# A decoder on one core: the root-mean-square norm taken from the layer norm's variance, base products of the last feed-forward issued ahead of its routing, and another order of the engines' work

## The edit

The root-mean-square norm's factor is worked out from the variance v of the layer norm before it: the normed values have mean 0 and mean square v / (v + LN_EPS), so both norms in one are (y - mean) * (v * (1 + RMS_EPS) + RMS_EPS * LN_EPS) ** -0.5. GpSimd makes this factor and its bias straight from `st[:, 8:10]`, ahead of l1_ln's own; c_xn on ScalarE applies them to `yb`, the sum that l1_ln reads as well, and writes to `gb`, from which c_xT reads. The step c_rms on ScalarE (square and sum) is gone. The base products of m_o are a TensorE step of their own, m_x, which takes the PSUM bank; m_o adds the experts' product to it. All tables but SP_ORDER are written anew.

```diff
-NORM_USE = {"l0": 1, "x0": 2, "f": 3, "l1": 4, "c_rms": 5, "c": 6, "m": 7}
+VAR_USE = {"l0": 1, "x0": 2, "f": 3, "l1": 4, "c_rms": 4, "c": 5, "m": 6}
+NORM_USE = {"l0": 1, "x0": 2, "f": 3, "c_rms": 4, "l1": 5, "c": 6, "m": 7}
...
+            by_bias = sorted(NORM_BY_ACT | {"c_rms"}, key=NORM_USE.get)
+
             def rstd(w, layer):
-                wait_use(pool, w, var_ready, NORM_USE[layer], 7)
-                of, eps = (12, RMS_EPS) if layer == "c_rms" else (9, LN_EPS)
-                nc.gpsimd.tensor_scalar(st[w.u][:, 10:11], st[w.u][:, of:of + 1], eps, None, ALU.add).then_inc(eps_added[w.u], 1)
+                wait_use(pool, w, var_ready, VAR_USE[layer], 6)
+
+                by, eps, held, factor = (1.0 + RMS_EPS, RMS_EPS * LN_EPS, 12, 14) if layer == "c_rms" else (1.0, LN_EPS, 10, 11)
+                nc.gpsimd.tensor_scalar(st[w.u][:, held:held + 1], st[w.u][:, 9:10], by, eps, ALU.mult, ALU.add).then_inc(eps_added[w.u], 1)
                 wait_use(pool, w, eps_added, NORM_USE[layer], 7)
-                by_root = nc.gpsimd.tensor_tensor(st[w.u][:, 11:12], st[w.u][:, 10:11], minus_half, ALU.pow)
-                if layer in NORM_BY_ACT:
+                by_root = nc.gpsimd.tensor_tensor(st[w.u][:, factor:factor + 1], st[w.u][:, held:held + 1], minus_half, ALU.pow)
+                if layer in by_bias:
                     by_root.then_inc(rstd_held[w.u], 1)
-                    pool.wait_ge(rstd_held[w.u], w.count(len(NORM_BY_ACT), sorted(NORM_BY_ACT, key=NORM_USE.get).index(layer) + 1))
-                    nc.gpsimd.tensor_scalar(st[w.u][:, 13:14], st[w.u][:, 8:9], st[w.u][:, 11:12], -1.0, ALU.mult, ALU.mult).then_inc(rstd_ready[w.u], 1)
+                    pool.wait_ge(rstd_held[w.u], w.count(len(by_bias), by_bias.index(layer) + 1))
+                    bias = 15 if layer == "c_rms" else 13
+                    nc.gpsimd.tensor_scalar(st[w.u][:, bias:bias + 1], st[w.u][:, 8:9], st[w.u][:, factor:factor + 1], -1.0, ALU.mult, ALU.mult).then_inc(rstd_ready[w.u], 1)
...
-                elif stage == "c_rms":
-                    wait_use(act, w, x_ready, X_USE["l1"], 6)
-                    nc.scalar.activation(yb[u][:, :], xs[u][:, :], ACT.Square, scale=float(D) ** -0.5, accum_out=st[u][:, 12:13]).then_inc(var_ready[u], 1)
                 elif stage == "c_xn":
                     wait_use(act, w, rstd_ready, NORM_USE["c_rms"], 7)
-                    nc.scalar.activation(yb[u][:, :], xs[u][:, :], ACT.Copy, scale=st[u][:, 11:12]).then_inc(xn_ready[u], 1)
+                    nc.scalar.activation(gb[u][:, :], yb[u][:, :], ACT.Identity, bias=st[u][:, 15:16], scale=st[u][:, 14:15]).then_inc(xn_ready[u], 1)
...
-                    residual(w, stage, xs[u][:, :])
+                    residual(w, "f_o" if stage == "f_o" else "m_x", xs[u][:, :])
...
-                    transpose2(w, stage, yb[u][:, :])
+                    transpose2(w, stage, gb[u][:, :])
...
+                elif stage == "m_x":
+                    if enters(PE_STEPS, w, stage, stage):
+                        wait_landed(pe, "w_m")
+                    wait_freed(pe, w, "m_xT")
+                    slot = wait_free(pe, w, stage)
+                    for k in range(KT):
+                        nc.tensor.matmul(at_bank(slot)[:, 0:D], xt[u][:, k, :], w_m[:, k, 0:D], start=(k == 0), stop=False, skip_group_check=True)
...
                 elif stage == "m_o":
                     wait_freed(pe, w, "m_b")
-                    slot = wait_free(pe, w, stage)
-                    for k in range(KT):
-                        nc.tensor.matmul(at_bank(slot)[:, 0:D], xt[u][:, k, :], w_m[:, k, 0:D], start=(k == 0), stop=False)
-                    nc.tensor.matmul(at_bank(slot)[:, 0:D], yb[u][:, 128:256], w_b[:, :], start=False, stop=True).then_inc(bank_full[slot], 1)
+                    slot = place(w, "m_x")
+                    nc.tensor.matmul(at_bank(slot)[:, 0:D], yb[u][:, 128:256], w_b[:, :], start=False, stop=True, skip_group_check=True).then_inc(bank_full[slot], 1)
```

Of the tables, the end of TensorE's, from l1_o of batch 15 on:

```diff
-l1_xT.15:4 l1_qkv.15:6*2 c_mx.14:4*2 c_P0.14:02*2 l1_P0.15:46 c_V0a.14:0*1 c_V0b.14 l1_V0a.15:1 l1_V0b.15 l1_o.15:4*2 m_b.12:5 m_b.13:2 m_o.13:5*2 m_o.12:4
-c_o.14:3 c_xT.15:2*3 c_qg.15:2*2 c_S0.15:60*3 m_xT.14:5 c_mx.15:4*9 m_a.14:5 c_P0.15:26 c_V0a.15:4*4 c_V0b.15 m_b.14:5 m_o.14:5*2 c_o.15:4 m_xT.15:0*12
-m_a.15:1*2 m_b.15:2*11 m_o.15:3*2
+c_mx.14:0*2 c_P0.14:64*2 l1_P0.15:02 c_V0a.14:6*1 c_V0b.14 l1_V0a.15:7 l1_V0b.15 m_b.13:0 l1_o.15:1*1 m_b.12:0 c_o.14:4 m_x.13:5 m_o.13 c_xT.15:4*3
+c_qg.15:2*2 m_x.12:3 c_S0.15:60 m_xT.14:2 m_x.14:2*2 m_a.14:5 m_o.12 c_mx.15:4 c_P0.15:60*2 c_V0a.15:4*4 c_V0b.15 m_b.14:3 m_o.14 c_o.15:3*4 m_xT.15:6*12
+m_a.15:7*2 m_x.15:6 m_b.15:7*8 m_o.15
```

More of the change, by code:

```diff
@@ L31 @@
[L31 to L66, removed]
@@ new lines @@
+l0_V0b.2 l0_S0.3:40 c_qg.0:3 f_xT.1:6 l0_V1a.2 l0_V1b.2 c_S0.0:40 f_gu0.1:6 f_gu1.1:3 l0_o.2:2 l0_S1.3:40 f_o.1:3 x0_S0.2:64 x0_S1.2:02 c_mx.0:6 l1_xT.1:7
+l1_qkv.1:6 c_P0.0:40 c_kv.2:2 c_V0a.0:3 c_V0b.0 l0_mx.3:6 l1_P0.1:40 x0_mx.2:7 x0_P0.2:26 c_o.0:4 l1_V0a.1:5 l1_V0b.1 x0_P1.2:20 l0_P0.3:64 l1_o.1:2 m_xT.0:3
+x0_V0.2:0 x0_V1.2 m_a.0:1 l0_P1.3:26 c_xT.1:0 l0_qkv.4:4 l0_V0a.3:0 l0_V0b.3 l0_V1a.3 l0_V1b.3 c_qg.1:1 f_xT.2:0 l0_S0.4:26 c_S0.1:40 f_gu0.2:2 f_gu1.2:6
+c_mx.1:7 l0_S1.4:40 l0_o.3:7 f_o.2:6 c_P0.1:24 x0_S0.3:06 l1_xT.2:2 c_V0a.1:3 c_V0b.1 x0_S1.3:40 l1_qkv.2:6 m_b.0:2 c_kv.3:3 m_x.0:2 m_o.0 x0_mx.3:4
@@ new lines @@
+l1_P0.2:06 x0_P0.3:42 c_o.1:0 l1_V0a.2:1 l1_V0b.2 x0_P1.3:46 l1_o.2:2 l0_mx.4:3 m_xT.1:1 x0_V0.3:0 x0_V1.3 l0_P0.4:46 l0_P1.4:20 c_xT.2:4 m_a.1:5 l0_qkv.5:6
+c_qg.2:4 l0_V0a.4:5 l0_V0b.4 c_S0.2:20 l0_V1a.4 l0_V1b.4 f_xT.3:4 l0_S0.5:62 f_gu0.3:4 f_gu1.3:0 l0_S1.5:62 l0_o.4:1 c_mx.2:0 f_o.3:4 c_P0.2:60 x0_S0.4:24
+c_V0a.2:6 l1_xT.3:7 x0_S1.4:02 c_V0b.2 l0_mx.5:7 l1_qkv.3:4 m_x.1:7 m_b.1:6 x0_mx.4:0 c_kv.4:1 m_o.1 l1_P0.3:24 x0_P0.4:06 c_o.2:2 l1_V0a.3:3 l1_V0b.3
+x0_P1.4:04 x0_V0.4:6 l1_o.3:7 l0_P0.5:20 l0_qkv.6:4 m_xT.2:7 x0_V1.4 l0_P1.5:20 m_a.2:7 c_xT.3:6 l0_V0a.5:4 l0_V0b.5 c_qg.3:5 l0_S0.6:20 l0_V1a.5 l0_V1b.5
@@ new lines @@
+f_xT.4:5 c_S0.3:62 f_gu0.4:4 f_gu1.4:0 l0_S1.6:62 l0_o.5:1 c_mx.3:0 f_o.4:4 c_P0.3:60 x0_S0.5:24 l1_xT.4:6 c_V0a.3:7 c_V0b.3 x0_S1.5:02 m_b.2:6 l1_qkv.4:4
+c_kv.5:7 m_x.2:6 m_o.2 x0_mx.5:0 l0_mx.6:1 l1_P0.4:24 x0_P0.5:06 c_o.3:2 l1_V0a.4:3 l1_V0b.4 x0_P1.5:04 l0_P0.6:62 l1_o.4:0 x0_V0.5:1 x0_V1.5 l0_qkv.7:4
+c_xT.4:0 m_xT.3:1 l0_P1.6:62 m_a.3:1 c_qg.4:0 l0_S0.7:46 l0_V0a.6:2 l0_V0b.6 l0_V1a.6 l0_V1b.6 f_xT.5:3 c_S0.4:04 f_gu0.5:6 f_gu1.5:3 l0_o.6:2 l0_S1.7:04
+c_mx.4:3 f_o.5:6 c_P0.4:20 x0_S0.6:46 l1_xT.5:2 c_V0a.4:3 c_V0b.4 x0_S1.6:04 l1_qkv.5:6 m_b.3:2 c_kv.6:3 m_x.3:2 m_o.3 l0_mx.7:0 x0_mx.6:1 l1_P0.5:46
@@ new lines @@
+x0_P0.6:02 c_o.4:4 l1_V0a.5:5 l1_V0b.5 x0_P1.6:06 l0_P0.7:24 l1_o.5:0 x0_V0.6:1 x0_V1.6 l0_qkv.8:6 l0_P1.7:20 m_xT.4:4 l0_V0a.7:5 l0_V0b.7 l0_V1a.7 c_xT.5:4
+l0_S0.8:62 l0_V1b.7 c_qg.5:4 m_a.4:5 f_xT.6:0 c_S0.5:62 f_gu0.6:0 f_gu1.6:4 l0_S1.8:62 l0_o.7:5 c_mx.5:4 f_o.6:0 m_b.4:1 c_P0.5:64 x0_S0.7:20 l1_xT.6:6
+c_V0a.5:7 c_V0b.5 x0_S1.7:42 l1_qkv.6:0 c_kv.7:6 m_x.4:7 m_o.4 x0_mx.7:4 l0_mx.8:5 l1_P0.6:20 x0_P0.7:46 c_o.5:2 l1_V0a.6:3 l1_V0b.6 x0_P1.7:40 l0_P0.8:62
+l1_o.6:4 m_xT.5:5 x0_V0.7:0 x0_V1.7 l0_qkv.9:4 l0_P1.8:60 l0_V0a.8:2 l0_V0b.8 c_xT.6:3 l0_S0.9:46 m_a.5:3 c_qg.6:0 f_xT.7:1 l0_V1a.8 l0_V1b.8 c_S0.6:46
@@ new lines @@
+f_gu0.7:0 f_gu1.7:3 l0_S1.9:46 l0_o.8:2 c_mx.6:3 f_o.7:0 c_P0.6:42 x0_S0.8:60 l1_xT.7:4 c_V0a.6:5 c_V0b.6 x0_S1.8:26 l1_qkv.7:0 m_b.5:4 l0_mx.9:5 c_kv.8:2
+m_x.5:3 m_o.5 x0_mx.8:6 l1_P0.7:40 x0_P0.8:62 c_o.6:4 l1_V0a.7:5 l1_V0b.7 x0_P1.8:60 l0_P0.9:24 l1_o.7:6 x0_V0.8:7 x0_V1.8 l0_qkv.10:0 m_xT.6:6 l0_P1.9:24
+m_a.6:7 c_xT.7:6 l0_S0.10:02 c_qg.7:6 f_xT.8:7 l0_V0a.9:4 l0_V0b.9 l0_V1a.9 l0_V1b.9 c_S0.7:06 f_gu0.8:2 f_gu1.8:5 l0_S1.10:06 l0_o.9:4 c_mx.7:5 f_o.8:2
+c_P0.7:04 x0_S0.9:62 l1_xT.8:0 c_V0a.7:1 c_V0b.7 x0_S1.9:46 l1_qkv.8:2 m_b.6:0 c_kv.9:1 m_x.6:0 x0_mx.9:4 m_o.6 l0_mx.10:5 l1_P0.8:62 x0_P0.9:40 c_o.7:6
@@ new lines @@
+l1_V0a.8:7 l1_V0b.8 x0_P1.9:42 l0_P0.10:06 l1_o.8:4 m_xT.7:5 x0_V0.9:2 x0_V1.9 l0_qkv.11:4 m_a.7:3 c_xT.8:2 l0_P1.10:06 c_qg.8:2 l0_S0.11:40 f_xT.9:3
+l0_V0a.10:6 l0_V0b.10 l0_V1a.10 l0_V1b.10 c_S0.8:24 f_gu0.9:0 f_gu1.9:7 l0_S1.11:24 l0_o.10:6 c_mx.8:7 f_o.9:0 c_P0.8:26 x0_S0.10:40 l1_xT.9:2 c_V0a.8:3
+c_V0b.8 x0_S1.10:64 l1_qkv.9:0 m_b.7:2 c_kv.10:3 m_x.7:2 l0_mx.11:6 m_o.7 x0_mx.10:7 l1_P0.9:40 x0_P0.10:62 c_o.8:4 l1_V0a.9:5 l1_V0b.9 x0_P1.10:60
+l0_P0.11:24 l1_o.9:6 x0_V0.10:7 x0_V1.10 l0_qkv.12:0 m_xT.8:6 l0_P1.11:24 l0_V0a.11:7 l0_V0b.11 c_xT.9:6 l0_S0.12:02 m_a.8:6 c_qg.9:4 f_xT.10:5 l0_V1a.11
@@ new lines @@
+l0_V1b.11 c_S0.9:02 f_gu0.10:4 f_gu1.10:6 l0_S1.12:02 c_mx.9:7 l0_o.11:4 f_o.10:5 m_b.8:4 c_P0.9:60 x0_S0.11:24 l1_xT.10:6 c_V0a.9:7 c_V0b.9 x0_S1.11:02
+l1_qkv.10:4 c_kv.11:6 m_x.8:7 m_o.8 l0_mx.12:0 x0_mx.11:1 l1_P0.10:24 x0_P0.11:06 c_o.9:2 l1_V0a.10:3 l1_V0b.10 x0_P1.11:04 l0_P0.12:62 l1_o.10:0 x0_V0.11:1
```

(25 more changed lines are left out.)

119 lines of the change are left out of this document (67 added, 52 removed).

## The computation

```python
def _layernorm(x, axis=-1, eps=1e-05):
    m = jnp.mean(x, axis=axis, keepdims=True)
    v = jnp.var(x, axis=axis, keepdims=True)
    return (x - m) / jnp.sqrt(v + eps)

def rmsnorm(x, w, eps=1e-06):                       # inside the second cross attention
    var = jnp.mean(x * x, axis=-1, keepdims=True)
    return x * jax.lax.rsqrt(var + eps) * w
...
# last feed-forward
base = jnp.einsum('btd,od->bto', x, weight)
logits = jnp.einsum('btd,ed->bte', x, router_w)
topk_vals, topk_idx = jax.lax.top_k(jax.nn.softmax(logits, axis=-1), 2)
...
return base + expert_out.reshape(B, T, OUT_F)
...
x = _layernorm(x + _L0_attn_ref(...))
x = _layernorm(x + _L0_xattn_ref(x, ctx_2048, ctx_2048))
x = _layernorm(x + _L0_ffn_ref(...))
x = _layernorm(x + _L1_attn_ref(...))
x = _layernorm(x + _L1_xattn_ref(x, ctx_2048, mask, norm_w, wq, wk, wv, wo, wg))
x = _layernorm(x + _L1_ffn_ref(x, weight, lora_A, lora_B, router_w))
```

## Baseline

| what | value |
|---|---|
| time, median of 3 | 780.12 us (779.42 to 780.3) |
| the profiled execution: its time, its span | 779.79 us, 778.0 us |
| granted TensorE clock, mean | 0.994 |
| busy PE / PEld / DVE / ACT / POOL | 741.1 / 579.5 / 577.7 / 308.5 / 126.5 us |
| chain that ended last | PE 82%, DVE 10%, issue 3%, ACT 2%, POOL 1% |

### Profiler output for the unedited kernel

How to read it: one execution, slowest core, us unless ns; L and a number is a source line. 1 busy time by engine, 2 the same in 40 slices (tenths; PEclk the granted TensorE clock), 3 DMA queues, 4 the chain that set the end, 5 groups by cost and what they waited for, 6 DMA issues and landing times.

```text
span 778.0 us, 26007 instructions
## 1 busy us (share of the span) xinstructions
PE 741.1 (95%) x11336; PEld 579.5 (74%) x11353; DVE 577.7 (74%) x1279; ACT 308.5 (40%) x593; POOL 126.5 (16%) x316
## 2 busy tenths in 40 slices
...
## 3 DMA queue, kind: packets, MB, share of 16 engines
...
## 4 chain that ended last, share of the span: by engine, by line
PE 82%; DVE 10%; issue 3%; ACT 2%; POOL 1%; DMA 1%; SPq 0%; POOLq 0%; DVEq 0%; ACTq 0%
PE psum L826 18%; PE psum L819 12%; PE psum L1067 10%; PE psum L944 8%; PE psum L861 4%; PE psum L853 4%; PE psum L959 4%; PE psum L895 3%; PE psum L840 3%; PE psum L812 3%; PE psum L882 3%; DVE nm L631 2%; DVE pb L775 2%; PE psum L911 2%; PE psum L873 2%
## 5 line engine op out<-in xcount | busy, mean ns | idle before, releaser
L631 DVE TENSOR_REDUCE nm<-psum 128x8 f32<-128x1024 f32 (+1 forms) x160 | 188.9, 1209 | 24.0 <-PE psum L840 19.4
L462 POOL TENSOR_SCALAR st<-st 128x1 f32<-128x1 f32 x112 | 24.8, 221 | 609.5 <-DVE st L640 581.9
L1067 PEld LDWEIGHTS psum<-xt,w_gu 128*128 128x128 f32 x704 | 80.0, 192 | 7.2 <-issue 6.7
L1067 PE MATMUL psum<-xt,w_gu 128*128 128x128 f32 x704 | 83.1, 277 | 0.3 <-DVE nm L631 0.2
L523 ACT ACTIVATE pb<-psum,small 128x1024 f32<-128x1024 f32 x64 | 69.5, 1112 | 29.3 <-PE psum L840 24.2
L523 ACT ACTIVATE pb<-psum 128x1024 f32<-128x1024 f32 x64 | 61.9, 1022 | 39.5 <-PE psum L886 39.5
L464 POOL TENSOR_TENSOR st<-st,small 128x1 f32<-128x1 f32 x112 | 64.0, 571 | 9.3
L666 DVE STREAM_TRANSPOSE kz<-psum 128x512 f32<-128x512 f32 x48 | 34.1, 711 | 30.8 <-PE psum L959 19.8
L647 DVE TENSOR_SCALAR xs<-yb,st 128x256 f32<-128x256 f32 x64 | 30.7, 481 | 33.8 <-POOL st L464 33.8
L944 PE MATMUL psum<-pb,v 128*32 128x128 f32 x1536 | 51.0, 275 | 1.1 <-ACT pb L523 0.6
L572 ACT ACTIVATE kz<-psum 128x512 f32<-128x512 f32 (+1 forms) x32 | 15.7, 491 | 90.5 <-PE psum L1067 90.5
(11 more groups left out here) (134 smaller groups left out, 1391.5 us busy)
## 6 DMA issues: line engine op xcount, KB each, us to landing
...
```

The costliest lines, as they stand in the source:

```text
L631: nc.vector.tensor_reduce(dst, at_bank(s).rearrange(dims, **kw), AX.X, ALU.max, negate=True).then_inc(bank_free[s], 1)
L1067: ins = nc.tensor.matmul(at_bank(s)[:, 128 * a:128 * a + 128], w_gu[:, k, first + 128 * a:first + 128 * a + 128], xt[u][:, k, :], start=(k ...
```

## Forecast, written ahead of the run

The prediction took TensorE to bound the middle and the last batches' chain across engines to bound the end. From 780.12 us it took 2.8 us (norm, base products) and 1.0 us (new order): 776.3 us, between 772.8 and 779.6.

## On the chip

About level: a run takes 0.48% less time than it did.

The changed kernel takes 775.69 us (median of 5 runs, 774.85 to 777.05) against 779.43 us for the kernel before beside it: a ratio of 0.9952, 95% interval 0.9937 to 0.9966, or 3.7 us less. The profiled execution of the changed kernel is the longest of its five, 777.05 us with a span of 775.2 us, so spans are compared here stretch by stretch and the gain in time is taken from the medians.

The account below looks back on a forecast made before the run.

Parts of the forecast that it names:

- Through the middle TensorE bounds the kernel: Middle: TensorE busy 117.65 of 120 us, so shorter waits matter little; new order and earlier c_xT given 1.0 us.
- The norm shortens the last batch's chain by 1.8 us: End, batch 15: between GpSimd's variance and c_xn, 2.83 us shrink to three short GpSimd steps, saving 1.8 us.
- the three GpSimd steps: End, batch 15, ahead of c_xn: an addition, a root and a bias, estimated at 0.95 us together.
- The base products ahead of the routing save 1.0 us: End, batch 15: base products, 1.07 us, go ahead of m_b into TensorE's wait for the routing, saving 1.0 us.
- The strongest way to the other side: All 16 batches: m_x holds its PSUM bank over the routing, costing 8 us, giving 785.3 us; chance of slower 0.13.
- the 2.8 us that the forecast gave to norm and base products together: End, batch 15's chain: 1.8 us from the norm and 1.0 us from the base products.

## Looking back

### Why the prediction was right, and by another sum

The forecast was 776.3 us, 3.8 us less than the 780.1 it started from; the measured time is 775.7 us, 3.7 us less than the 779.4 measured beside it. The total is right, the sum behind it is not: one term was 2.3 us too small, and a loss of 2.1 us was not in it. That the two nearly cancel is luck.

The main cause of the measured gain is the new order in the head and the middle, together with the norm that it is fitted to. With the new norm throughout, but the new order only up to the feed-forward of the last batch (its gate and up products) and the order of before from there on, the kernel took 776.23 us against 779.57: 3.3 of the 3.7 us, with an interval from 2.3 to 4.4. In the trace of the changed kernel the last batch's feed-forward begins at 713.20 us, in that of the kernel before at 716.58, with the same steps done but for zeros. Neither half was seen to give that alone: the new norm in the old order took 779.63 us against 779.62, and the new order with the old norm 804.59 us, though that was tried with the old norm's sum of squares in one place of ScalarE's table only.

Step by step:

- *Through the middle TensorE bounds the kernel, so shorter waits there are worth little, 1.0 us with the new order.* This is the term that was mis-sized: head and middle gave 3.4 us in the trace, 3.3 us timed. I took 117.65 busy us in 120 as the measure of what could be had. But that figure is the same in both kernels, while the time between the feed-forwards of batch 0 and batch 15 went from 654.8 to 651.0 us: 1.4 us of this is work that the new order does earlier, in the head, and 2.4 us is a shorter middle, 0.16 us a batch on average. It is not that zeros were left out: the new table has 15 matmuls on zeros in this part, the old one 11. TensorE's idle time there falls by 1.0 us (16.6 to 15.6); the rest lies in busy time whose ends are modelled, and which waits it comes from stays open.
- *The norm shortens the last batch's chain by 1.8 us.* The size was somewhat high, and the condition was missing. From GpSimd's first step to the scaling by the norm (c_xn) the time went from 2.83 to 1.51 us, 1.3 us less, with the root at 0.84 us; with the new norm alone, where the root took 0.55 us, it was 1.23. The forecast had put the three GpSimd steps at 0.95 us, by the 0.22 us of an addition. But TensorE works through its list: in the old order the transpose of the normed rows stood behind a product of an earlier batch and three matmuls on zeros, so the norm alone gained 0.0 us. With one step of that list moved away, and nine zeros dropped, it gained 1.5 us (778.08 us against 779.58). The prediction counted the chain of the operands and did not ask what stood ahead of the transpose on TensorE.
- *The base products ahead of the routing save 1.0 us.* Right by itself: put ahead for the last batch alone, in the old kernel, they saved 0.9 us (778.76 us against 779.62, with an interval from 0.1 to 1.6).
- *What was not foreseen: zeros that wait for a bank.* For the last batch the new table puts eight matmuls on zeros ahead of m_b, the transpose of what the routing leaves, to run while VectorE does the routing. They take bank 7 of PSUM, where TensorE leaves its results, and the step ahead of them on that bank is m_a, the logits, whose result VectorE reads until the routing's last step. So they began when they should have ended, and the chain waited behind them, 3.56 us in the trace. With these zeros in a free bank the kernel took 773.55 us, 2.1 us less than the changed kernel. The diff had both bank numbers behind the colons, `m_a.15:7*2` and `m_b.15:7*8`, so this could have been read ahead.
- *The strongest way to the other side: the base products (m_x) hold their bank over the routing, half a microsecond in each of 16 batches.* It did not come about as a slowdown, and the new table leaves little room for it: m_x stands ahead of m_b for batches 1, 14 and 15 alone, and behind it for the other thirteen. The loss from a bank did come, through the zeros and once, at the end.

The terms as timed add up: 3.3 us (head and middle) + 1.5 us (norm at the end) + 0.9 us (base products) - 2.1 us (zeros) = 3.6 us, against 3.7 us measured. They come from separate kernels, so the agreement within 0.1 us is closer than their intervals allow one to claim. One trace bears out the end as forecast: with the zeros in a free bank, 58.6 us lie between the start of the last batch's feed-forward and the end of the span (712.86 to 771.5), where 61.4 lay before (716.58 to 778.0). That is the 2.8 us that the forecast gave to norm and base products together, though the order of the end is new there too, so the two shares can't be read from it.
